# A decoder layer on one Trainium2 core: the query turned at the end of a step into a convolution bank, another order on GpSimd, all slot sums on TensorE, three result arrays, full expert blocks first

## The chip, the cores and the metric

The kernel runs on one core of a Trainium2 chip (trn2). A core has TensorE (PE, matrix products into PSUM banks), VectorE (DVE), ScalarE (ACT), GpSimd (POOL) and SyncE (SP, which here issues most DMA transfers); they run side by side, each works its own list of instructions in order, and semaphores tie them together. The metric is the device time of one execution in microseconds (us), lower is better.

## What is computed

One decoder layer over 16 batches of 128 tokens with 256 channels: latent attention, a long causal convolution that mixes the context with the query, and a mixture of experts. The attention is left alone by the change. What matters:

```python
    x = x + _L0_attn_ref(_layernorm(x, axis=-1), ...)
    x = x + _L0_xattn_ref(ctx_2048, ctx_2048, _layernorm(x, axis=-1), ssm_kernel, D, 8)
    x = x + _L0_ffn_ref(_layernorm(x, axis=-1), gate_w, w13, w2, sw13, sw2)

    # _L0_xattn_ref: 16 heads of 8 channels, L = 256
    kv = jnp.einsum('bhil,bhjl->bijhl', k_, v_)
    y = irfft(rfft(kv, n=2 * L) * rfft(ssm_kernel, n=2 * L))[..., :L]     # a causal convolution
    out = y + kv * D
    out = jnp.einsum('bijhl,bhil->bjhl', out, q_)

    # _L0_ffn_ref: 16 experts, each token goes to 6, hidden width 176; two shared halves see all tokens
    scores = softmax(x @ gate_w.T); topk_w, topk_ids = top_k(scores, 6); topk_w /= topk_w.sum(-1)
    out = sum over experts e of c_e * swiglu_e(x)  +  swiglu_shared(x)
```

## The kernel before

It has three stages that follow each other.

**Attention** (`batch` in each engine's part): 16 batches, software-pipelined, about 12.9 us each. Meanwhile GpSimd splits the expert weights into two parts each for products of fp32 quality, and SyncE loads weights, x and residuals. Two arrays in DRAM that gather expert results are prepared here: `routed_odd` (`acc` in the code) is filled with zeros by one DMA (line 456), and 128 spare rows of the output too.

**Steps** (`all_steps`, line 386): 16 tiles, one for each head (128 tokens each: 16 batches by 8 rows), in 18 steps. In step s, tile `cur` = s is convolved and mixed, tile `x` = s-1 is normalised and gated, tile `sh` = s-2 goes through the shared experts and is scattered, and the query and the context products of `nx` = s+1 are prepared. Steps 3 to 12 run in a hardware loop on all engines but GpSimd and hold registers for semaphore values; the others are written out. On TensorE (`step`, line 1510 on) the pieces of a step are: `conv` 0 and 1, `rank`, `up` twice, `conv` 2, `turn_x3`, `turn_q` (a transpose of the normalised query `xq`, which lies in `lent_rest`, into the bank of `down`), `conv` 3, `add_slots` of half 0, `gate`, `turn_h`, `down`, `add_slots` of half 1. `conv` 0 and 2 use the first convolution bank, 1 and 3 the second. VectorE multiplies each convolution's result with the query into nine slots per half (`mix` 0 to 3), adds slots 4 to 7 onto 0 to 3 (`pair_slots`, line 1031), and TensorE adds the five slots that are left by matmuls with the identity (`add_slots`, line 1430). `make_x3` adds the residual, `norm_x3` normalises (line 1047), `q_statistics`, `norm_q` (line 997) and `toep_diag` prepare the next tile. ScalarE copies the turned query (`take_qT`), rounds and does the exponent and SiLU, with a table load for each change of function. GpSimd computes reciprocal roots for both normalisations (`rstd_of`, lines 628 and 630), makes the context products (`make_kv`, line 382, two halves per tile) and issues six indirect scatters per tile that put the rows into the regions of their experts (`scatter`, line 647, three and three).

**Blocks** (`all_blocks`): VectorE and TensorE make a table (`make_table`, `turn_table`, `read_table`) of which 128-row block of which expert comes when; the kernel is built for the most blocks there can be, 111, and unused ones read spare rows. After the last tile SyncE writes one block of padding behind each expert's rows (16 DMAs, line 516), one spare block (line 517), waits for all of them, and loads the blocks (line 511) into a ring of 8 buffers `x_blk`. TensorE turns a block two steps ahead, multiplies up, turns the hidden rows, multiplies down; ScalarE copies the result to one of 4 `y_out`; GpSimd adds it by an indirect accumulating DMA (line 677) to the output for even blocks and to `routed_odd` for odd ones, since two such DMAs into one array must not overlap. A block's row buffer is free when its own scatter has landed, as the row numbers lie in it. At the end one accumulating DMA of 2 MB (line 681) adds `routed_odd` to the output.

Each engine's program is in the order of its `step` functions; an instruction whose semaphore is not there holds all that stand behind it on its engine.

## Times and profile before

| | us |
|---|---|
| median of 3 runs | 926.62 (925.06 to 932.99) |
| the profiled execution | 931.83 |
| its span, first to last instruction | 930.0 |
| its mean granted TensorE clock | 0.856 of full |

Busy time over the span of the profiled execution: TensorE 696.8 us (75%), its weight loads 614.7, VectorE 530.0 (57%), ScalarE 379.4 (41%), GpSimd 455.1 (49%). In 40 equal slices the page shows the tenths of busy time and of the granted TensorE clock (slices of 23.25 us):

```profile
PE   4899999997556666666666666749888888898860
POOL 6544555453234444444444444615566666666660
PEclk9999999999777777777777777759999999999995
DMA  3432323221111111111111111284667666777664
```

The first ten slices are the attention, the fifteen that follow the steps, the rest the blocks. A busy share says little by itself where the stages have different limits: what counts is which wait ends last in a step or in a block. The page's chain of waits, followed back from the last instruction, names that. "Idle before" in a row is the time that the engine stood still just ahead of the instruction, and the name behind the arrow is what ended it.

### The profile page before, as it was taken

The page shows a single profiled execution, that of the slowest core. Times are in us where ns is not written, and L with a number is a line of the kernel's source. Part 1 is how long each engine was busy: PE and PEld are TensorE (multiplying, and loading weights), DVE is VectorE, ACT ScalarE, POOL GpSimd, SP SyncE. Part 2 cuts the span into 40 slices and gives each one's busy share as a digit, 9 for nine tenths or more (in the row PEclk, how much of TensorE's full clock was granted, in tenths as well). Part 3 has the DMA queues.
Part 4 walks back from the last instruction along what each step waited for, and adds up shares of the span by engine and source line. Part 5 has one row for each costly group of instructions (what it writes and reads, how often), then busy time and mean ns, then how long its engine had stood idle before and what let it go on. Part 6 is the DMA issues. An engine that isn't in the chain of part 4 may idle for free.

```text
span 930.0 us, 16159 instructions
## 1 busy us (share of the span) xinstructions
PE 696.8 (75%) x4328; PEld 614.7 (66%) x4343; DVE 530.0 (57%) x1613; ACT 379.4 (41%) x1052; POOL 455.1 (49%) x494
## 2 busy tenths in 40 slices
PE   4899999997556666666666666749888888898860
PEld 3888888886345555555555555738788778887860
DVE  4799888986555555555555545615445455554530
ACT  3677777774012222222222222315455555555540
POOL 6544555453234444444444444615566666666660
PEclk9999999999777777777777777759999999999995
DMA  3432323221111111111111111284667666777664
GB/s 123 145 95 88 93 65 94 83 83 57 31 39 62 63 61 61 61 62 61 58 59 58 60 59 39 102 175 73 103 104 115 111 110 110 111 114 109 115 82 96
DMA packets 64929, 78.82 MB, mean 85 GB/s; under 512 B 7793, under 2 KB 59249, under 8 KB 64625
## 3 DMA queue, kind: packets, MB, share of 16 engines
q1 hardware_dynamic: 44016, 48.15, 19.0%
q0 software_dynamic: 20864, 30.08, 18.7%
q8 instruction: 25, 0.41, 0.2%
q14 instruction: 24, 0.19, 0.1%
HBM read 41.30 MB, written 38.99 MB: 86 GB/s over the span
## 4 chain that ended last, share of the span: by engine, by line
PE 41%; DMA 26%; DVE 10%; POOL 9%; issue 8%; ACT 3%; SPq 1%; POOLq 0%; DVEq 0%; ACTq 0%
DMA routed_odd<-scratch 14%; DMA out_x<-scratch 8%; PE bank L1430 7%; PE bank L1421 7%; PE bank L1330 4%; POOL routed_rows L647 4%; PE bank L1306 3%; DVE lent_rest L997 3%; POOL scratch L382 2%; PE bank L1344 2%; DMA scratch<-routed_rows 2%; POOL rstd L630 2%; PE bank L1313 2%; PE bank L1276 2%; DVE keys_split L900 2%
## 5 line engine op out<-in xcount | busy, mean ns | idle before, releaser
L677 POOL DMA_INDIRECT out_x<-scratch x56 | 86.9, 1552 | 64.0 <-ACT scratch L834 27.6
L677 POOL DMA_INDIRECT routed_odd<-scratch x55 | 85.5, 1555 | 62.0 <-DMA routed_odd<-scratch 46.0
L647 POOL DMA_INDIRECT routed_rows<-scratch,slots x96 | 97.8, 1019 | 27.2 <-issue 27.2
L1097 DVE SCALAR_TENSOR_TENSOR scratch<-scratch,bank 128x176 f32<-128x176 f32 x111 | 44.2, 398 | 116.9 <-ACT scratch L818 116.9
L1249 PE MATMUL bank<-wu_hi,xT_hi 128*128 (+1 forms) x286 | 97.2, 340 | 4.9 <-DVE xT_lo L1221 4.3
L1250 PE MATMUL bank<-wu_lo,xT_hi 128*128 (+1 forms) x286 | 94.4, 330 | 0.0
L1251 PE MATMUL bank<-wu_hi,xT_lo 128*128 (+1 forms) x286 | 94.1, 329 | 0.0
L1407 PE MATMUL bank<-ident,lent_rest 128*128 128x128 f32 x32 | 10.9, 444 | 103.7 <-DVE lent_rest L997 103.7
L628 POOL TENSOR_TENSOR ve<-x_mv,eps 128x1 f32<-128x1 f32 x16 | 3.0, 186 | 171.9 <-DVE x_mv L989 171.9
L1421 PE MATMUL bank<-scratch 128*128 128x256 f32 (+1 forms) x192 | 84.2, 576 | 0.1
L729 ACT ACTIVATE scratch<-bank,nmax 128x128 f32<-128x128 f32 x256 | 72.0, 391 | 18.1 <-DVE nmax L927 17.8
L1407 PEld LDWEIGHTS bank<-ident,lent_rest 128*128 128x128 f32 x32 | 4.6, 200 | 108.4 <-DVE lent_rest L997 98.9
L1551 PE MATMUL bank<-ident,scratch 128*128 128x128 f32 x222 | 46.8, 295 | 39.0 <-DMA scratch<-routed_rows 38.4
L1430 PEld LDWEIGHTS bank<-ident,scratch 128*128 128x128 f32 x320 | 68.2, 309 | 11.1 <-issue 9.1
L1022 DVE TENSOR_TENSOR scratch<-bank,lent_rest 128x256 f32<-128x256 f32 x64 | 31.2, 487 | 71.7 <-PE bank L1421 68.1
L1471 PE MATMUL bank<-wd_hi,hT_hi 128*128 (+1 forms) x143 | 53.7, 376 | 22.6 <-DVE hT_lo L1110 22.4
L1430 PE MATMUL bank<-ident,scratch 128*128 128x128 f32 x320 | 68.9, 394 | 1.2 <-DVE scratch L1031 1.2
L818 ACT ACTIVATE scratch<-bank 128x176 f32<-128x176 f32 x111 | 35.3, 318 | 76.6 <-PE bank L1251 76.6
L1330 PEld LDWEIGHTS bank<-scratch 128*128 128x128 f32 x512 | 63.7, 192 | 1.9 <-issue 1.2
L1221 DVE TENSOR_TENSOR xT_lo<-bank,xT_hi 128x256 fp32r<-128x256 f32 x111 | 46.5, 419 | 29.1 <-ACT xT_hi L827 29.0
L1330 PE MATMUL bank<-scratch 128*128 128x17 f32 x512 | 62.0, 254 | 1.0 <-DVE scratch L920 1.0
L827 ACT CAST xT_hi<-bank 128x256 fp32r<-128x256 f32 x111 | 41.7, 376 | 46.3 <-PE bank L1551 45.5
(185 smaller groups left out, 2023.5 us busy)
## 6 DMA issues: line engine op xcount, KB each, us to landing
scratch<-routed_rows SPq DMA_DIRECT2D x111, 136.5 KB, 2.5
scratch<-in_w_up SPq DMA_DIRECT2D x16, 396.0 KB, 3.3
scratch<-in_w_dn SPq DMA_DIRECT2D x16, 288.0 KB, 3.9
scratch<-in_x SPq DMA_DIRECT2D x32, 128.0 KB, 2.1
scratch<-in_ctx_t SPq DMA_DIRECT2D x16, 192.0 KB, 2.4
routed_rows<-pad_row SPq DMA_DIRECT2D x17, 136.5 KB, 6.7
routed_odd<-pad_row SPq DMA_DIRECT2D x1, 2176.0 KB, 9.1
scratch<-in_toep SPq DMA_DIRECT2D x16, 128.5 KB, 2.4
```

The costliest lines, as they stand in the source:

```text
L647: g.indirect_dma_start(xs, bass.IndirectOffsetOnAxis(ap=slots[:, t.p * 8 + k:t.p * 8 + k + 1], axis=0), rows[t.p], None).then_inc(x_scatte ...
L677: g.indirect_dma_start(acc if b % 2 else out_rows, bass.IndirectOffsetOnAxis(ap=ids, axis=0), y_out[b % 4], None, compute_op=ALU.add).then ...
L729: ins = a.activation(probs[:, (s % 8) * P:(s % 8 + 1) * P], score_b[r][:, (s % 4) * P:(s % 4 + 1) * P], ACT.Exp, bias=nmax[:, s:s + 1])
L1221: v.tensor_tensor(xT_lo[b % 2][:, :, :], xb_b[b % 2][:, 0:D].rearrange("p (c n) -> p c n", c=DC), xT_hi[b % 2][:, :, :].bitcast(F32), ALU. ...
L1249: mm(out_ap, s_hi, m_hi, start=first, stop=False, skip_group_check=True)
L1250: mm(out_ap, s_hi, m_lo, start=False, stop=False, skip_group_check=True)
L1251: return mm(out_ap, s_lo, m_hi, start=False, stop=last, skip_group_check=True)
L1330: ins = mm(pv_b[:, o:o + DH + 1], probsT[:, q:q + P], vals[:, h, :], start=True, stop=True)
L1421: ins = mm(conv_b[u % 2][:, 0:cols], toep_in[t.p][:, (lc - mc) * P:(lc - mc + 1) * P], kv[t.p][:, o:o + cols], start=(mc == 0), stop=(mc = ...
L1430: ins = mm(sums[:, lc * P:(lc + 1) * P], z[lc][:, s * GP:(s + 1) * GP], ident[:, :], start=(s == SUMMED[0]), stop=(s == SUMMED[-1]), skip_ ...
L1471: mm(dst, hi, wd_hi[:, cols], start=begin, stop=False, skip_group_check=True)
L1551: ins = nc.tensor.transpose(xb_b[b % 2][:, c * P:(c + 1) * P], x_blk[b % AHEAD][:, c * P:(c + 1) * P], ident[:, :])
```

## The change

In the steps:
- TensorE: `turn_q` moves from behind `turn_x3` to behind `down`, and writes to the first convolution bank instead of the bank of `down`; it waits until `mix` 2 has read that bank, and `conv` 0 waits until ScalarE has copied the query. `add_slots` of half 0 moves ahead of `conv` 3, and both halves add nine slots instead of five.
- VectorE: `pair_slots` is gone, `norm_q` and `toep_diag` move behind `rest_h`. ScalarE: `take_qT` comes last.
- GpSimd: the first `make_kv` leads the step, the second comes after the last scatter.
- The hardware loop goes; all steps are written out, and `hold` (a small memset that stood ahead of some waits in the loop) with it.

In the blocks: three result arrays (the output, `routed_sum1`, `routed_sum2`) in turn, so there is a second zero fill in the attention and a second 2 MB sum at the end, one after the other. The table first lists up to 96 full blocks, then one last, partly filled block of each of the 16 experts in fixed order: 112 blocks. The loads of full blocks no longer wait for the padding, which only block 96 on needs; the spare block is written before the steps.

```diff
-NBLK = (TOKENS * TOP + E * (P - 1)) // P
+FULL = TOKENS * TOP // P
+NBLK = FULL + E
+ARRAYS = 3
-        turned_q = down_b[:, 0:D]
+        turned_q = conv_b[0][:, 0:D]
...
@@ sync
+            for a in accs:
+                rows_of = a.rearrange("(q p) c -> p q c", p=P)
+                sp.dma_start(rows_of, pad_row[:, 0:D].unsqueeze(1).broadcast_to([P, (TOKENS + DUMP) // P, D])).then_inc(
+                    rows_cleared, 16)
...
-                wait(sp, y_added[b % 2], (b // 2 - AHEAD // 2 + 1) * 16)
+                if b >= AHEAD:
+                    sp.wait_ge(y_added[(b - AHEAD) % ARRAYS], ((b - AHEAD) // ARRAYS + 1) * 16)
+                if b == FULL:
+                    sp.wait_ge(rows_padded, 16 * E)
                 sp.dma_start(x_blk[b % AHEAD], xs[bass.ds(first, P), :]).then_inc(x_blk_loaded[b % AHEAD], 16)
...
-            sp.wait_ge(rows_padded, 16 * (E + 1))
+            sp.wait_ge(spare_padded, 16)
@@ gpsimd, step
+                if nx:
+                    make_kv(nx, 0)
                 if x:
                     rstd_of(x, x3_mv, x3_stats, x3_rstd, 1)
                 if sh:
                     scatter(sh, 0, 3)
                 if nx:
-                    make_kv(nx, 0)
                     rstd_of(nx, q_mv, q_stats, q_rstd, 0)
+                if sh:
+                    scatter(sh, 3, TOP)
                 if nx:
                     make_kv(nx, 1)
-                if sh:
-                    scatter(sh, 3, TOP)
...
-                wait(pool, y_added[b % 2], b // 2 * 16)
+                wait(pool, y_added[b % ARRAYS], b // ARRAYS * 16)
...
+            for i in range(1, ARRAYS):
+                pool.wait_ge(y_added[i], (NBLK + ARRAYS - 1 - i) // ARRAYS * 16)
+                g.dma_start(out_rows[0:TOKENS, :], accs[i - 1][0:TOKENS, :], accum_op=ALU.add,
+                            max_dma_last_dim=8192).then_inc(out_summed, 16)
+                pool.wait_ge(out_summed, 16 * i)
@@ vector, step
                 if cur:
-                    pair_slots(cur, 0)
                     mix(cur, 2)
                 if x:
                     rest_x3(x)
-                if nx:
-                    norm_q(nx)
-                    toep_diag(nx)
                 if cur:
                     mix(cur, 3)
                 if x:
                     gate_maximum(x)
                 if sh:
                     rest_h(sh)
-                if cur:
-                    pair_slots(cur, 1)
+                if nx:
+                    norm_q(nx)
+                    toep_diag(nx)
@@ tensor
-                wait(pe, out_made, t.n - 3)
+                wait(pe, conv_taken, t.n * 4 - 1)
...
+                if u == 0:
+                    pe.wait_ge(qT_ready, t.n + 1)
...
-                for s in SUMMED:
+                for s in range(SLOTS):
...
                 if x:
                     turn_x3(x)
-                if nx:
-                    turn_q(nx)
                 if cur:
+                    add_slots(cur, 0)
                     conv(cur, 3)
-                    add_slots(cur, 0)
                 if x:
                     gate(x)
                 if sh:
                     turn_h(sh)
                     down(sh)
+                if nx:
+                    turn_q(nx)
                 if cur:
                     add_slots(cur, 1)
```

TensorE's list before, in the middle of step 2 (line 1421 is a convolution, 1439 `turn_x3`, 1407 `turn_q`, 1430 `add_slots`, 1249 and 1250 the gate):

```order
L1421 MATMUL bank<-scratch 128x256 x2
L1439 MATMUL bank<-ident,scratch 128x128 x2
L1407 MATMUL bank<-ident,lent_rest 128x128 x2
L1421 MATMUL bank<-scratch 128x384 x2
L1430 MATMUL bank<-ident,scratch 128x128 x5
L1249 MATMUL bank<-gw_hi,xT_hi 128x16
```

The same place in the changed kernel (now line 1412 is a convolution, 1430 `turn_x3`, 1421 `add_slots`, 1238 the gate):

```order
L1412 MATMUL bank<-scratch 128x256 x2
L1430 MATMUL bank<-ident,scratch 128x128 x2
L1421 MATMUL bank<-ident,scratch 128x128 x9
L1412 MATMUL bank<-scratch 128x384 x2
L1238 MATMUL bank<-gw_hi,xT_hi 128x16
```

The turned query is gone from here, and the sums of half 0, nine instead of five, stand ahead of the last convolution. At the end of the same step, changed kernel (1465 and 1466 end `down`, 1396 is `turn_q`):

```order
L1465 MATMUL bank<-wd_rest,hT_hi 128x256
L1466 MATMUL bank<-wd_rest,hT_lo 128x256
L1396 MATMUL bank<-ident,lent_rest 128x128 x2
L1421 MATMUL bank<-ident,scratch 128x128 x9
L1412 MATMUL bank<-scratch 128x256
L1412 MATMUL bank<-scratch 128x384
```

There the query's turn now stands between `down` and the sums of half 1, with the next step's first two convolutions behind them.

GpSimd's list for step 3 before (lines 628 and 630 are the reciprocal root, of `x_mv` for `norm_x3` and of `q_mv` for `norm_q`; 647 a scatter, 382 half of `make_kv`):

```order
L628 TENSOR_TENSOR ve<-x_mv,eps 128x1
L630 TENSOR_TENSOR rstd<-ve,half_neg 128x1
L647 DMA routed_rows<-scratch,slots 34945x273 x3
L382 TENSOR_TENSOR scratch<-scratch 128x640
L628 TENSOR_TENSOR ve<-q_mv,eps 128x1
L630 TENSOR_TENSOR rstd<-ve,half_neg 128x1
L382 TENSOR_TENSOR scratch<-scratch 128x640
L647 DMA routed_rows<-scratch,slots 34945x273 x3
```

And in the changed kernel, from the last product of one step to the same place in the next (lines 627, 629, 646 and 380):

```order
L380 TENSOR_TENSOR scratch<-scratch 128x640 x2
L627 TENSOR_TENSOR ve<-x_mv,eps 128x1
L629 TENSOR_TENSOR rstd<-ve,half_neg 128x1
L646 DMA routed_rows<-scratch,slots 34945x273 x3
L627 TENSOR_TENSOR ve<-q_mv,eps 128x1
L629 TENSOR_TENSOR rstd<-ve,half_neg 128x1
L646 DMA routed_rows<-scratch,slots 34945x273 x3
L380 TENSOR_TENSOR scratch<-scratch 128x640 x2
```

The two products now stand together across the border of two steps, out of the way between the scatters and the query's root.

## Rows read from the trace of the kernel before

**Rows 1.** Chain of waits in order of time (start us, us, what): first convolutions of steps 2 and 15.

```profile
268.11 1.08 PE bank L1421 x4
...
575.62 1.43 PE bank L1421 x4
```

**Rows 2.** Timeline of TensorE (start, us, engine, line, operation, [idle before <-releaser]), steps 12 and 13.

```profile
524.04 0.38 PE L1471 MATMUL bank<-wd_hi,hT_hi 128*128 128x256 f32 x1 [1.40 <-DVE hT_lo L1110]
...
539.85 0.69 PE L1407 MATMUL bank<-ident,lent_rest 128*128 128x128 f32 x2 [6.91 <-DVE lent_rest L997]
```

**Rows 3.** Timeline of GpSimd in step 13.

```profile
532.19 1.16 POOL L647 DMA_INDIRECT routed_rows<-scratch,slots  x1 [0.20 <-issue]
...
535.90 1.50 POOL L382 TENSOR_TENSOR scratch<-scratch 128x640 f32<-128x640 f32 x1
...
538.17 1.48 POOL L382 TENSOR_TENSOR scratch<-scratch 128x640 f32<-128x640 f32 x1
```

**Rows 4.** Timeline of VectorE in step 13: norm_x3 and norm_q.

```profile
532.03 0.41 DVE L1047 TENSOR_SCALAR scratch<-scratch,x_mv,rstd 128x256 f32<-128x256 f32 x1 [0.18 <-POOL rstd L630]
...
538.22 1.58 DVE L997 TENSOR_SCALAR lent_rest<-scratch,q_mv,rstd 128x256 f32<-128x256 f32 x1 [2.61 <-POOL rstd L630]
```

**Rows 5.** Timeline of TensorE, first up matmuls of two blocks.

```profile
630.48 0.32 PE L1249 MATMUL bank<-wu_hi,xT_hi 128*128 x1
...
632.46 0.32 PE L1249 MATMUL bank<-wu_hi,xT_hi 128*128 x1
```

**Rows 6.** Line 677, the accumulating scatters (duration ns min/median/max, first and last start).

```profile
L677 POOL DMA_INDIRECT out_x<-scratch x56: 1542/1550/1633, 631.9 to 905.8; - x56
...
DMA to landing us min/median/max: 3.5/4.0/5.6
```

**Rows 7.** Timeline of TensorE in step 15.

```profile
575.41 1.63 PE L1421 MATMUL bank<-scratch 128*128 128x256 f32 x4
...
580.53 1.46 PE L1421 MATMUL bank<-scratch 128*128 128x384 f32 x4
581.84 1.38 PE L1430 MATMUL bank<-ident,scratch 128*128 128x128 f32 x10
...
587.42 2.33 PE L1430 MATMUL bank<-ident,scratch 128*128 128x128 f32 x10
589.55 0.43 PE L1454 MATMUL bank<-mask,before 128*128 128x16 f32 x2
```

**Rows 8.** Line 511, loads of a block's rows.

```profile
DMA to landing us min/median/max: 2.0/2.5/4.0
```

**Rows 9.** Stretches (us, busy (x) of TensorE, in the last row of all engines, PEclk, DMA share, GB/s).

```profile
524.50:525.00 0.50, 0.50 (x7) 0.99 0.00 0
525.00:525.50 0.50, 0.50 (x5) 0.50 0.00 0
516.00:539.83 23.83, 15.51 (x72) 13.01 (x72) 12.12 (x44) 5.07 (x10) 10.59 (x13) 0.71 0.20 61
```

**Rows 10.** DMA issues on the page (xcount, KB each, us to landing): the zero fill.

```profile
routed_odd<-pad_row SPq DMA_DIRECT2D x1, 2176.0 KB, 9.1
```

**Rows 11.** Timeline of the attention: a load of x, and the use of its data.

```profile
46.14 0.35 SPq L417 DMA_DIRECT2D scratch<-in_x  x1
...
53.91 0.42 DVE L857 BATCH_NORM_STATS2 st<-scratch 128x6 f32<-128x256 f32 x1
```

**Rows 12.** Chain of waits at the change to the blocks.

```profile
612.64 7.00 DMA routed_rows<-pad_row
...
620.53 2.02 DMA scratch<-routed_rows
```

**Rows 13.** The stretch of the blocks (us, busy by engine, PEclk, DMA share, GB/s).

```profile
640.00:905.00 265.00, 229.37 (x1575) 212.35 (x1573) 131.66 (x416) 135.52 (x419) 166.13 (x107) 0.98 0.68 108
```

**Rows 14.** DMA issues: the last sum (xcount, KB, us to landing).

```profile
out_x<-routed_odd POOLq DMA_DIRECT2D x1, 2048.0 KB, 13.0
```

105 lines of the change are left out of this document (42 added, 63 removed).

## Prediction

> **What bounds the kernel now.** I read the stage table by stretches first, then the chain of waits in order of time, then the timeline of single steps and blocks. The kernel has three stages, and each has its own limit. Up to 231 us the attention runs with TensorE nearly always busy; the change leaves that stage alone but for one more zero fill. From 238 to 612 us come the 18 pipelined steps. In the chain of waits the first two convolutions of step 2 stand at 268.11 and those of step 15 at 575.62 [rows 1], so 13 steps (2 to 14) take 307.5 us, 23.65 us each. From 622 to 905 us come 111 blocks, and last one 2 MB sum.
>
> Inside a step the reader should see one long hole on TensorE: the turn of the next tile's query sat idle 6.91 us until `lent_rest` was written [rows 2]. Followed back: VectorE's `norm_q` started at 538.22 after 2.61 us idle and took 1.58 us; it waited for GpSimd's reciprocal root, which stood behind three scatters (first at 532.19) and a `make_kv` product of 1.50 us at 535.90 [rows 3, 4]. The 1.58 us is itself a collision: `make_kv`'s second half starts at 538.17 beside it, while the like instruction `norm_x3`, with no such product beside it, takes 0.41 us [rows 3, 4]. So each step pays queueing on GpSimd, then a blocked VectorE, then a TensorE that has the rest of the step queued behind the turn.
>
> In the blocks the limit is another. TensorE can do a block in 1.98 us (start to start of its first `up` matmul, 630.48 to 632.46, where nothing waited) [rows 5], but the 111 accumulating scatters start from 631.9 to 905.8, 2.49 us apart [rows 6]. Two arrays take turns, and a scatter into one may start only when the last into the same has landed: 4.0 us landing at the median [rows 6] and about 0.75 us to wait and issue makes 4.75 us for two blocks, near what is seen. TensorE's share of waiting is the echo of that.
>
> **The step, worked out.** Step 15 before has no next tile, so it has no turned query: it is nearly the new step. It runs from its first convolution at 575.41 to the rank matmul of the next at 589.55, 14.14 us [rows 7]. To it I add:
> - Convolution 3 stood beside VectorE's mixing; now the sums of half 0 come first and it stands behind them: its four instructions take 1.46 us [rows 7]. +1.46.
> - All nine slots on TensorE instead of five: each fp32 matmul is two instructions, so ten become 18 per half. Ten take 1.38 us at full clock and 2.33 us at half [rows 7], so eight more cost 1.1 or 1.9 us. I take half 0 at full and half 1 at half clock, as in step 15: +3.0.
> - The turn of the query with its hand-over, now after `down`: the pair is 0.69 us long at half clock [rows 2], its start-to-start less: +0.3. It finds `xq` ready: scatters and second root end long before.
> - VectorE loses `pair_slots` and gets the query statistics in the same place: 0.
> Sum 18.9 us. Against 23.65 that is 4.75 us for each of 13 steps: **-61.8 us**.
>
> Is anything else late then? GpSimd's own row is now product, root, 3 scatters, root, 3 scatters, product: from the first scatter to the product it needs 3.7 us for three (532.19 to 535.90 [rows 3]), so 2 x 3.7 + 2 x 1.5 + 2 x 0.8 = 12.0 us. The second product must be done before the next step's first convolution, and the next context load waits for it: issue and landing 2.8 us (my estimate from row loads landing in 2.5 us [rows 8]) close a loop of 15 us. Below 18.9, so it is covered; were TensorE faster than 15 us, this would be the limit. If `norm_q` meets that product it takes up to 1.6 us, under `down`: 0. The first convolution now waits for `qT_ready`, with the conv matmuls, rank and `up` queued behind it; ScalarE copies during the 18 sum instructions, so 0, and if that cover were gone 0.6 us a step. The query's table order on ScalarE (exponent first) is under `down` too. Fully written-out steps drop the loop's register work: 0, bounded by 0 and -0.5 us a step.
>
> The clock is the open term. Before, TensorE idled 1.40 us ahead of `down` at 524.04, and the granted clock fell from 0.99 to 0.50 at 525.0 [rows 2, 9]. The new step keeps that gap and has another of up to 2 us ahead of the sums of half 0. If neither costs clock: half 1 saves 0.8 and the slow first convolutions about 1.1, so 17.0 us. If both do: conv 3, gate and half 0 run at half clock too, +2.6, so 21.5 us. These are the ends.
>
> The Trainium skill, page "TensorE: Matmul & The Clock Gate" (section "Loop structure matters more than you think"), says that matmul work kept dense, with only VectorE work between, stays at full clock; by it the step would be 17.0 us and the sum 24.7 us lower. The row of 1.40 us idle speaks against it here, so I go by the row.
>
> **Edges of the steps.** Step 0 waits little for its neighbour's query before; it now pays the extra sums and a late convolution 3: +1. Step 1 before was hit by the collision on `norm_x3`: -2. Steps 15 to 17 pay conv 3 and the extra sums with no query wait to win back, part of it under the scatters: +2.5. Together **+1.5**; bounds -2 and +6.
>
> **Second zero fill.** The first lands in 9.1 us [rows 10]; the load of x issued behind it at 46.14 is used at 53.91 [rows 11]. A second one delays that load by at most 9.1 us, against 7.8 us less about 2 us of landing. **+1**; bounds 0 and 5.
>
> **Into the blocks.** Before, the spare pad went last (issued 612.64, 7.00 us), and the first load was issued at 620.53 [rows 12]. Now the loads wait only for the last scatters and the table, but enter the queue behind 16 pads. I take **-2.5**; bounds 0 and -6. One more link in the table is 0.2 us, hidden behind the scatters.
>
> **The blocks.** With three arrays the turn-taking gives 4.75/3 = 1.6 us. GpSimd needs 1.55 us each plus 0.3, 1.85 [rows 6]; TensorE 1.98. What comes next is the ring of eight row buffers: `down` of a block ends at the end of step b+2; +0.7 to copy and issue, +4.0 to land, +0.4 for SyncE, +2.5 for the load [rows 6, 8], and the turn of block b+8 stands 0.6 into step b+6, 3.6 steps later. 7.6/3.6 = 2.1 us. The engines' share is 0.68 now [rows 13], so 1.69 us of 16 engines per block; at 2.1 us it is 0.8, and landings will stretch a little. I take 2.2; ends 2.0 (TensorE) and 2.49 (nothing won). There are 112 blocks, so 111 gaps x 2.2 = 244.2 against 273.9: **-29.7**.
>
> The skill's page "DMA: Bandwidth & Descriptors" (section "Issuing engines are not separate DMA queues") says that GpSimd's and SyncE's transfers run on the same 16 engines and interleave; by it a third scatter in flight lengthens the others, which is the mechanism of the third rival below.
>
> **The last sums.** One 2 MB sum lands 13.0 us after its issue [rows 14]. The second waits for the first: 13.0 + 0.3. **+13.3**, hidden by nothing; if it overlapped at all it would be less, but its wait forbids that.
>
> **Sum.** -61.8 + 1.5 + 1.0 - 2.5 - 29.7 + 13.3 = -78.2 us. The profiled execution took 931.8 us (span 930.0), so it would take 853.6. The median of the runs is 926.6, 5.2 lower; taking that, **848 us**.
>
> **Rivals.**
> - *Clock kept full in the steps*, 17.0 us: 848 - 24.7 = 824. For: more work and less idle; against: 1.40 us idle cost it. 0.10.
> - *Clock lost twice a step*, 21.5 us: 848 + 33.8 = 882. For: two gaps; against: they do not always fall so that the clock drops. 0.18.
> - *Blocks not faster*, 2.49 us: row ring and shared DMA engines stretch the landings as fast as the array turns free them: 848 + 32 = 880. For: landings reach 5.6 us already [rows 6]; against: share 0.68. 0.14.
> - *Slower than before*: the steps run at half clock throughout. A step's matmuls are busy 15.51 us at a mean clock of 0.71 [rows 9], 11.0 us at full; with 16 more sums 13.2, at half 26.4, plus 3.4 us of gaps, 29.8 us: 848 + 142 = 990. It decides from a step of 18.9 + 78.2/13 = 24.9 us on. Against: before, even with a 7 us hole the clock comes back each step. 0.03.
> - *The reorder wins nothing* because GpSimd's row still holds the step (kv behind late context loads): it needs 15 us, so unlikely; 848 + 61.8 = 910. 0.05.
> - The forecast, step 17.9 to 20.5 and blocks 2.1 to 2.35: 0.50.
>
> Range 820 to 890; it leaves out the half-clock case, the reorder that wins nothing, and clock lost twice together with slow blocks. About 1% is what a measurement of this kernel can tell from no change. Faster 0.95, within 1% 0.02, slower 0.03.
>
> **What would show it.** The turn of the query stands after `down` with nearly no idle; steps 2 to 14 are 18.9 us apart in the chain; clock near 0.8 in the steps; GpSimd waits at the end of a step, not TensorE; accumulating scatters 2.2 us apart with SyncE waiting less for them; two POOL sums 13.3 us apart at the end. It is wrong if TensorE's longest waits in a step are elsewhere than ahead of `down` and of the first sums, or if the scatters land in over 5 us.

## The result, and the profile after

| | before | after |
|---|---|---|
| median, us | 929.81 (925.06 to 933.15, 4 runs) | 799.47 (796.65 to 809.9, 4 runs) |
| ratio | | 0.8587 (95% interval 0.853 to 0.8645) |
| profiled execution, its span, us | 931.83, 930.0 | 801.70, 800.0 |
| mean granted TensorE clock | 0.856 | 0.931 |

The direction was right and the size was not: 848 was predicted, and 799.5 lies 20 us below the range. One of the four executions, 809.9, was a slow one: the fast ones of the changed kernel took 796.65 to 801.70 us (median 797.2), and ratios and comparisons below go by fast ones. These are two of the rows of the page of the changed kernel in 40 slices (now 20 us each); steps 0 to 14 fill slices 13 to 24.

```profile
PE   3899999999957898898989887498999999999910
PEclk9999999999968999989999997599999999999975
```

TensorE stood at 6 tenths through the steps before and stands at 7 to 9 now, with the clock at 8 to 9 where it was 7. The answer to [rows 1], in the chain of waits in order of time:

```profile
265.13 1.08 PE bank L1412 x4
...
468.68 1.08 PE bank L1412 x4
```

Steps 2 to 14 take 203.55 us, 15.66 each, where they took 23.65. The whole difference of the spans, cut at the same places in both traces:

| stretch | before | after | change | predicted |
|---|---|---|---|---|
| start to first convolution | 238.2 | 240.8 | +2.6 | +1.0 |
| steps 0 and 1 | 29.9 | 24.3 | -5.5 | -1 |
| steps 2 to 14 | 307.5 | 203.6 | -104.0 | -61.8 |
| step 15 to the first load of a block | 44.9 | 41.5 | -3.4 | 0 (+2.5 - 2.5) |
| first load to first accumulating scatter | 11.4 | 12.4 | +1.1 | 0 |
| first to last accumulating scatter | 273.9 | 243.2 | -30.7 | -29.7 |
| last scatter to the end | 24.2 | 34.2 | +10.0 | +13.3 |
| sum | 930.0 | 800.0 | -130 | -78.2 |

So of the 52 us that the sum was short, 42 lie in the 13 steps. Every other stretch, the three arrays included, was within 5 us.

One step in the timeline of TensorE of the changed kernel (start, us, engine, line; in brackets the idle time before and what ended it). It answers to [rows 2] and [rows 7]:

```profile
426.12 0.45 PE L1430 MATMUL bank<-ident,scratch 128*128 128x128 f32 x2 [0.34 <-DVE scratch L1041]
426.40 2.17 PE L1421 MATMUL bank<-ident,scratch 128*128 128x128 f32 x18
428.41 1.46 PE L1412 MATMUL bank<-scratch 128*128 128x384 f32 x4
...
430.29 0.66 PE L1457 MATMUL bank<-ident,scratch 128*128 128x128 f32 x4
432.34 0.38 PE L1462 MATMUL bank<-wd_hi,hT_hi 128*128 128x256 f32 x1 [1.40 <-DVE hT_lo L1101]
```

The turn of x3, the 18 sum instructions of half 0, convolution 3, the gate, the turn of h: they follow one another. The turn of the query stands behind `down` with no idle ahead of it, and the hole of 6.91 us of [rows 2] is gone. The sums of half 0 do not wait at all, where the prediction had a second gap. What is left is the 1.40 us ahead of `down`, unchanged, and 0.3 to 0.7 us ahead of the turn of x3.

What that gap does to the clock is seen in stretches (us; busy of PE, PEld, DVE, ACT, POOL; granted clock; DMA share; GB/s). The first two are two whole steps. The third lies behind the gap in the first of them, which ends at 416.21, and the last behind the gap of the second, which ends at 432.34:

```profile
409.50:425.60 16.10, 14.21 (x88) 12.85 (x88) 11.53 (x39) 5.07 (x10) 10.59 (x12) 0.89 0.24 82
425.60:440.50 14.90, 12.99 (x89) 11.28 (x88) 11.10 (x39) 5.07 (x10) 10.59 (x13) 1.00 0.34 104
...
416.50:419.50 3.00, 3.00 (x17) 3.00 (x17) 2.46 (x6) 1.21 (x6) 2.67 (x3) 0.52 0.25 93
...
433.00:436.00 3.00, 3.00 (x28) 3.00 (x27) 2.56 (x7) 2.07 (x5) 2.46 (x2) 1.00 0.28 93
```

The same gap of 1.40 us is followed by some 3 us near half clock (1.2 GHz) in the first step and by full clock (2.4 GHz) in the second, and the first is 1.2 us longer. Counted from gap to gap, steps are either 14.9 or 16.1 to 16.3 us long, mostly in turn: between 290 and 450 us six of eleven such gaps are followed by slow sums (2.6 to 3.4 us in place of 2.17).

The accumulating scatters (line 675, durations in ns, first and last start; below it what GpSimd waited for ahead of them, us and times), which answer to [rows 6], and the 2 MB sums and the zero fills from the page, which answer to [rows 14] and [rows 10]:

```profile
L675 POOL DMA_INDIRECT routed_sum<-scratch x74: 1547/1558/1588, 524.5 to 764.0; - x74
L675 POOL DMA_INDIRECT out_x<-scratch x38: 1554/1558/1632, 522.6 to 765.8; - x38
...
  ACT scratch L835: 79.9, 85
  DMA routed_sum<-scratch: 7.0, 16
```

```profile
routed_sum<-pad_row SPq DMA_DIRECT2D x2, 2176.0 KB, 11.9
...
out_x<-routed_sum POOLq DMA_DIRECT2D x2, 2048.0 KB, 12.7
```

They are 2.19 us apart (243.2 / 111), and GpSimd waits for ScalarE's copy of the result, no longer for the scatter before: the turn-taking is gone as a limit. The last lines of the chain show the two sums, one behind the other:

```profile
771.28 12.79 DMA out_x<-routed_sum
...
784.36 0.90 POOL out_x L680
```

### The profile page after: what moved, and what is told of

The parts are those of the page before. It is cut to its first block, busy times and chain, and to the rows that moved or that the text cites. A ratio compares the mean times of both kernels' runs of the same rounds, so it can differ in the third digit from the quotient of the medians.

```text
span 800.0 us, 16121 instructions
## 1 busy us (share of the span) xinstructions
PE 672.3 (84%) x4614; PEld 607.4 (76%) x4614; DVE 513.4 (64%) x1536; ACT 378.8 (47%) x1056; POOL 458.2 (57%) x496
## 4 chain that ended last, share of the span: by engine, by line
PE 28%; DMA 14%; POOL 12%; issue 8%; DVE 3%; ACT 1%; SPq 0%; POOLq 0%; DVEq 0%
PE bank L1421 6%; POOL routed_rows L646 5%; DMA scratch<-routed_rows 4%; DMA out_x<-scratch 3%; PE bank L1412 3%; DMA routed_sum<-scratch 3%; PE bank L1238 2%; PE bank L1240 2%; PE bank L1239 2%; POOL routed_sum L675 2%; PE bank L1541 2%; POOL scratch L380 2%; PE bank L1457 2%; DMA out_x<-routed_sum 2%; DMA scratch<-in_ctx_t 2%
## 5 line engine op out<-in xcount | busy, mean ns | idle before, releaser
L675 POOL DMA_INDIRECT routed_sum<-scratch x74 | 115.2, 1557 | 46.8 <-ACT scratch L835 40.6
L675 POOL DMA_INDIRECT out_x<-scratch x38 | 59.3, 1560 | 44.4 <-ACT scratch L835 39.3
L1421 PE MATMUL bank<-ident,scratch 128*128 128x128 f32 x576 | 77.3, 294 | 0.0
L1421 PEld LDWEIGHTS bank<-ident,scratch 128*128 128x128 f32 x576 | 75.6, 212 | 0.2
L380 POOL TENSOR_TENSOR scratch<-scratch 128x640 f32<-128x640 f32 x32 | 48.0, 1502 | 38.5 <-DMA scratch<-in_ctx_t 38.2
L1412 PE MATMUL bank<-scratch 128*128 128x256 f32 (+1 forms) x192 | 61.6, 446 | 1.2 <-ACT lent_rest L781 0.7
L1541 PE MATMUL bank<-ident,scratch 128*128 128x128 f32 x224 | 45.6, 287 | 17.5 <-DMA scratch<-routed_rows 17.0
L1238 PEld LDWEIGHTS bank<-wu_hi,xT_hi 128*128 128x128 f32 x288 | 55.2, 192 | 5.2 <-issue 5.1
L1240 PEld LDWEIGHTS bank<-wu_hi,xT_lo 128*128 128x128 f32 x288 | 55.3, 192 | 0.0
L1239 PEld LDWEIGHTS bank<-wu_lo,xT_hi 128*128 128x128 f32 x288 | 55.3, 192 | 0.0
L1457 PE MATMUL bank<-ident,scratch 128*128 128x128 f32 x288 | 53.5, 276 | 1.5 <-DVE scratch L1087 1.3
```

What stands on the lines that cost most here:

```text
L380: return eng.tensor_tensor(dst.rearrange("p (d g) -> p d g", d=OFFS), once, windows(c, OFFS), ALU.mult)
L675: g.indirect_dma_start(targets[b % ARRAYS], bass.IndirectOffsetOnAxis(ap=ids, axis=0), y_out[b % Y_BUFS], None, compute_op=ALU.add).then_i ...
L1238: mm(out_ap, s_hi, m_hi, start=first, stop=False, skip_group_check=True)
L1239: mm(out_ap, s_hi, m_lo, start=False, stop=False, skip_group_check=True)
L1240: return mm(out_ap, s_lo, m_hi, start=False, stop=last, skip_group_check=True)
L1412: ins = mm(conv_b[u % 2][:, 0:cols], toep_in[t.p][:, (lc - mc) * P:(lc - mc + 1) * P], kv[t.p][:, o:o + cols], start=(mc == 0), stop=(mc = ...
```

## The experiments

Each is one edit on the changed kernel unless told otherwise. All ran in the company of the kernel before: 931.24 us (runs 1, 2, 6 and 10 below), 932.23 (3 to 5 and 7), 929.20 (8, 9 and 11), 931.33 (12). "Step" is the mean period of steps 2 to 14, read from the starts of `norm_x3` or of the convolutions (the two agree within 0.02 us but in experiment 4, 17.09 and 17.20). It comes from the one traced execution of each kernel, and executions differ: 796.65 and 801.70 us are both of the changed kernel, 0.4 us a step if all of it lay in the 13 steps.

| kernel | us (lowest to highest) | ratio to before (95%) | step |
|---|---|---|---|
| changed | 799.47 (796.65 to 809.9) | 0.8587 (0.853, 0.8645) | 15.66 |
| 1 sums of half 0 wait for mixture 2 | 831.17 (828.76 to 837.91) | 0.895 (0.8891, 0.9009) | 17.03 |
| 2 GpSimd's old order | 794.37 (792.2 to 797.14) | 0.8552 (0.8513, 0.8591) | 14.69 |
| 3 query's turn back | 876.4 (875.16 to 876.83) | 0.9392 (0.9372, 0.9412) | 20.44 |
| 4 slots summed in pairs again | 830.65 (827.32 to 832.38) | 0.8912 (0.8889, 0.8934) | 17.09 |
| 5 two arrays | 818.05 (814.0 to 820.04) | 0.8766 (0.8731, 0.8802) | 15.68 |
| 6 query's turn and GpSimd's order back | 919.86 (916.73 to 928.16) | 0.9887 (0.9856, 0.9919) | 23.82 |
| 7 ring of 12 | 779.12 (777.27 to 780.17) | 0.8347 (0.8326, 0.8369) | 15.47 |
| 8 ring of 12 and GpSimd's old order | 769.54 (768.74 to 771.13) | 0.8274 (0.8242, 0.8306) | 14.69 |
| 9 as 8, query turned ahead of `down` | 793.63 (792.2 to 796.13) | 0.8534 (0.8498, 0.857) | 16.73 |
| 10 two context buffers | 804.8 (800.97 to 809.48) | 0.8654 (0.8619, 0.8689) | 15.53 |
| 11 mask ahead of the subtraction | 796.65 (795.85 to 802.66) | 0.858 (0.8533, 0.8628) | 15.42 |
| 12 query in VectorE's own wait | 790.98 (788.67 to 793.5) | 0.8484 (0.8422, 0.8546) | 16.77 |

### 1. The wait that the prediction had assumed

```diff
-                pe.wait_ge(conv_taken, t.n * 4 + 2 * lc + 2)
+                pe.wait_ge(conv_taken, t.n * 4 + (4 if lc else 3))
```

> The changed kernel, but the slot sums of half 0 wait until mix 2 is done as well, the dependency that my prediction had laid out; they only need mixes 0 and 1. Theory A (the step was faster than forecast because half 0's sums really run beside mix 2): TensorE idles some 1.9 us more ahead of these sums, part of it comes with a lost clock, steps go from 15.7 to 17.5 to 18.5 us, total 825 to 845. Theory B (the layout of the step was right and only the clock came out better): no difference, 797 to 805.

Measured: 831.2 us, step 17.03. The group of waits between 300 and 460 us (engine, line, what it waited for: us, times, longest), in which there was no such line before this edit:

```profile
PE bank L1421 <- DVE scratch L1026: 16.0, 9, 1.9
```

and the same place in the timeline, a second gap in each step:

```profile
414.67 2.28 PE L1421 MATMUL bank<-ident,scratch 128*128 128x128 f32 x18 [1.82 <-DVE scratch L1026]
```

Half 0's slots come from the products of convolutions 0 and 1. So the sums wait for mixtures 0 and 1 alone, and in the changed kernel they run while VectorE still takes the query's statistics and mixture 2. With the wait that I had laid out the step is 1.37 us longer; the time is in theory A's range and the step just below it. It is also 17.0, not 18.9: even with both gaps the mean clock from 300 to 460 us is 0.96. Two of its steps, from one gap ahead of `down` to the next, without and with a fall of the clock:

```profile
369.83:386.43 16.60, 13.29 (x89) 11.32 (x89) 10.80 (x40) 5.07 (x11) 10.69 (x13) 1.00 0.28 87
402.86:420.71 17.85, 14.63 (x88) 12.90 (x88) 10.60 (x40) 5.07 (x11) 10.55 (x13) 0.90 0.25 81
```

Without a fall a step is 16.4 to 16.6 us here and 14.9 in the changed kernel, so without a fall of the clock the layout is worth 1.6 us. The forecast for this layout at full clock was 17.0, some 0.5 too much. What is left of the miss is the clock: 1.9 us a step were set down for it, and in the changed kernel it takes 0.8 (15.66 less 14.9).

### 2. GpSimd's order undone

```diff
-                if nx:
-                    make_kv(nx, 0)
                 if x:
                     rstd_of(x, x3_mv, x3_stats, x3_rstd, 1)
                 if sh:
                     scatter(sh, 0, 3)
                 if nx:
+                    make_kv(nx, 0)
                     rstd_of(nx, q_mv, q_stats, q_rstd, 0)
-                if sh:
-                    scatter(sh, 3, TOP)
                 if nx:
                     make_kv(nx, 1)
+                if sh:
+                    scatter(sh, 3, TOP)
```

> The changed kernel with GpSimd's old order (three scatters, both context products around the query's root, three scatters). Theory A (a step is now set by the loop of products, context load and six scatters on GpSimd, with TensorE just below): the context load is then hidden by the last three scatters and the query's root is late by 1.5 us, which its new place covers; 790 to 802. Theory B (the order on GpSimd is what the step gained from): the query is late again, steps 1.5 to 2.7 us longer, 820 to 840.

Measured: 794.4 us, step 14.69, as theory A had it: about 3 us less than the changed kernel's 797.2, and 9.5 less by the spans of the two traces. The intervals of the two ratios overlap, so this pair alone does not show a difference. Experiments 7 and 8 are the same pair with a longer ring, 779.1 and 769.5 us with no overlap (0.7 to 0.8 us a step). So the new order on GpSimd is worth nothing once the query is turned late; it costs a little. In the changed kernel the second product of one tile and the first of the next are neighbours on GpSimd and share one buffer for the context, and the load between them is waited for (first row; 2.5 us each). Here that row is missing, and the waits ahead of the turn of x3 (second row, changed kernel) are gone too, and the mean clock there is 0.97 in place of 0.94. Both parts show in the steps: without a fall of the clock they are 14.2 us in place of 14.9, and three of eleven gaps ahead of `down` are followed by a fall in place of six:

```profile
POOL scratch L380 <- DMA scratch<-in_ctx_t: 25.3, 10, 2.6
...
PE bank L1430 <- DVE scratch L1041: 5.5, 11, 0.7
```

### 3. The query's turn back, alone

With it go the bank (that of `down` again), VectorE's `norm_q` and `toep_diag` (behind `rest_x3`) and ScalarE's `take_qT`.

```diff
                 if x:
                     turn_x3(x)
+                if nx:
+                    turn_q(nx)
                 if cur:
                     add_slots(cur, 0)
...
                     down(sh)
-                if nx:
-                    turn_q(nx)
```

> Undone: the place of the query's turn. It goes back to right behind the turn of x3, ahead of the sums of half 0, into the bank of down, with VectorE's normalisation behind the rest of x3. The other three parts (GpSimd's order, 18 sum instructions a half on TensorE, three arrays with full blocks first) stay as in the changed kernel. Theory A (the early turn made TensorE stop for the normalised query in every step, and the stop also cost the clock for the sums and convolution 3 behind it; that stop was nearly all of the step's gain): the step goes from 15.66 us back to 22 to 24, 13 x 7 = 90 us more, 875 to 905 us. The kernel with both this and GpSimd's order undone gave 919.9 us and a step of 23.8. Rival B (GpSimd's order is what brings the query's root in time, and the place alone costs little): the step stays under 19 us and the time under 845. Between them, with the new order on GpSimd the root is ready earlier, and the stop is shorter: step 20.8, 870 us.

Measured: 876.4 us, step 20.44: the case between the two theories, within 0.4 us a step. The hole is back, shorter than in [rows 2], since the root no longer stands behind a product and `norm_q` meets none (0.41 us in place of 1.58 in [rows 4]). Timelines of TensorE and VectorE of this kernel:

```profile
405.88 0.44 PE L1396 MATMUL bank<-ident,lent_rest 128*128 128x128 f32 x2 [4.34 <-DVE lent_rest L997]
406.16 3.70 PE L1421 MATMUL bank<-ident,scratch 128*128 128x128 f32 x18
```

```profile
405.41 0.41 DVE L997 TENSOR_SCALAR lent_rest<-scratch,q_mv,rstd 128x256 f32<-128x256 f32 x1 [1.88 <-POOL rstd L629]
```

The 18 sums behind the hole take 3.59 to 4.00 us in all of the eight steps between 290 and 450 us, in place of 2.17 in the changed kernel: that is what the hole costs in clock.

### 6. Both back

Experiments 2 and 3 together, so that all that is left of the change in the steps is the nine slots summed on TensorE, the sums of half 0 ahead of convolution 3, and the written-out steps.

> The changed kernel with the query's turn, its normalisation and its copy at their old places and in the old bank, and GpSimd's old order; nine sums and unrolled steps stay. If the 6.9 us hole at the query's turn was the whole story of the step, it comes back: steps about 23 us, 905 to 925. If the written-out loop or the missing pairing gave part of it, steps stay under 21 us, below 880.

Measured: 919.9 us, step 23.82, against 23.65 before. Read with 2 and 3 the two reorders are a table: query early, GpSimd's old order 23.82, new order 20.44; query late, old order 14.69, new order 15.66. With the query early the new order on GpSimd saves 3.4 us a step, and with the query late it costs 1.0 in these traces (0.7 by the medians of experiments 7 and 8). The late turn saves 4.8 us with the new order and 9.1 with the old. It is the change in the steps; GpSimd's order is the weaker of two cures for the same hole.

### 4. The slots in pairs again

```diff
-                for s in range(SLOTS):
+                for s in SUMMED:
...
+            def pair_slots(t, lc):
+                v.tensor_tensor(z[lc][:, 0:4 * GP], z[lc][:, 0:4 * GP], z[lc][:, 4 * GP:8 * GP],
+                                ALU.add).then_inc(slots_paired, 1)
```

> Undone: the slot sums on TensorE alone. VectorE again adds arrays 4 to 7 to 0 to 3 in pairs, 2 x 0.67 us a step, and TensorE sums five arrays, 10 instructions a half in place of 18. The rest is the changed kernel's. Theory A (TensorE's sums of half 0 now lie beside the statistics of the query and mixture 2 and cost nothing, and the loop over GpSimd's context products sets part of the step): the step moves by under 0.5 us either way, 793 to 806 us. Rival B (the sums lie on TensorE's path, as my forecast had them at 3.0 us a step for both halves): the step falls by 1.5 to 3 us and the time to 765 to 780. Rival C (VectorE's work sets the step): 1.34 us a step more, 817.

Measured: 830.7 us, step 17.09. None of the three theories had it. The direction is that of C, but the price is 1.43 us a step with 16 matmul instructions fewer on TensorE, where C had 1.34 without counting them. A group of lines, and a wait, both from 300 to 460 us (busy us, mean ns of one; idle before, and what ended it):

```profile
L1033 DVE TENSOR_TENSOR scratch<-scratch 128x512 f32<-128x512 f32 x18 | 17.0, 945 | 0.0
```

```profile
PE bank L1432 <- DVE scratch L1033: 16.9, 9, 2.0
```

TensorE waits 1.9 us a step for the pair sums: they are the last link ahead of the matmuls, where the single slots had been ready long before. The mean of a pair sum is 0.95 us, where I had 0.67 from before, and that of `norm_q` 1.04 in place of 0.40, and the mean clock is 0.88 in place of 0.94. The long pair sums are few: 14 of the 18 keep 0.66 to 0.68 us, and the four others (1.14 to 2.75) each overlap a GpSimd product, which is what lengthens such instructions in experiments 10 to 12. So part of the price, 0.5 us a step, hangs on where GpSimd's products lie; with its old order the pairs were not tried. By the medians the price is larger than by the trace, 33 us in all. Eight more matmul instructions a half on TensorE, which I had charged with 3.0 us a step, so save at least 1.4 in this kernel.

### 5 and 7. What sets the blocks

```diff
-ARRAYS = 3
+ARRAYS = 2
```

> Undone in part: two result arrays in place of three (the blocks go round over two, one final sum in place of two, one zero fill in place of two). Full blocks first stays. Theory A (what made the blocks shorter is that a block's accumulating scatter waits for the one of the block three before in place of two before): scatters come at 2.5 us in place of 2.19, 111 x 0.3 = 34 us more, less 13 for one final sum and 1 for the fill: 815 to 822 us. Rival B (the three arrays are not what sets the blocks; GpSimd's issues, ScalarE's evictions or the loads are): still 2.19 us a block, and 784 to 788 us.

Experiment 7 has the row buffers laid out anew in the same memory:

```diff
-AHEAD = 8
+AHEAD = 12
```

> Added to the changed kernel: a ring of 12 in place of 8 for the blocks' gathered weights, so the loads may run four blocks further ahead. Theory A (in the blocks TensorE waits 17 us for loads, and the 2.19 us a block between scatters over 111 blocks is above TensorE's 2.0 because of it): 2.02 to 2.08 us a block, 12 to 19 us less, 780 to 788 us. Rival B (the transfers' own rate or ScalarE's evictions set the 2.19): no change within 3 us, 796 to 802.

Measured: 818.1 and 779.1 us, theory A in both, with the second 1 us below its range. The scatters' line of the kernel with two arrays, then of that with the ring of 12:

```profile
L675 POOL DMA_INDIRECT out_x<-scratch x56: 1547/1555/1633, 520.8 to 792.3; - x56
L675 POOL DMA_INDIRECT routed_sum<-scratch x56: 1551/1557/1587, 522.7 to 794.3; - x56
...
  DMA routed_sum<-scratch: 63.1, 45
```

```profile
L677 POOL DMA_INDIRECT routed_sum<-scratch x74: 1547/1557/1587, 524.1 to 742.1; - x74
L677 POOL DMA_INDIRECT out_x<-scratch x38: 1553/1557/1631, 522.1 to 743.9; - x38
```

Two arrays: (794.3 - 520.8) / 111 = 2.46 us a block, with GpSimd waiting for the scatters' landing, as before the change (2.49 there: the full blocks first, which this kernel keeps, are worth little in the blocks). Three arrays and a ring of 12: (743.9 - 522.1) / 111 = 2.00 us, TensorE's own time in [rows 5]. TensorE's stretch from 530 to 740 us, changed kernel and then ring of 12:

```profile
530.00:740.00 210.00, 199.46 (x1426) 187.91 (x1425) 118.08 (x378) 120.40 (x380) 147.12 (x95) 1.00 0.75 124
```

```profile
530.00:740.00 210.00, 209.75 (x1567) 205.93 (x1566) 129.42 (x418) 129.41 (x419) 163.04 (x105) 1.00 0.83 133
```

The three limits of a block are now all measured: turns between two arrays 2.46, the ring of eight row buffers 2.19, TensorE 2.00. Three arrays had uncovered the ring. (What the expectation calls a ring for gathered weights is the ring of the blocks' rows.) The DMA engines are busy at 0.83 with the longer ring, and the scatters land no later (3.9 us at the median in both).

### 8. The best version

> Two edits together on the changed kernel: GpSimd's old order in a step (root of x3 first, both context products behind the scatters' first half) and the ring of 12 for the blocks. Alone they gave 794.4 (5 us less) and 779.1 (20 us less). Theory A (they act at different stages, the steps and the blocks, and add up): 799.5 - 5 - 20 = 774, with a range of 771 to 778, the steps at 14.7 us and the blocks at 2.03. Rival B (the ring in the same memory, or a changed meeting of GpSimd's and VectorE's work, gives one of them back): 778 to 785.

Measured: 769.5 us, some 4 us below theory A's 774 and 1.5 below its range. It beats the kernel before by 17% (ratio 0.8274) and the changed one by 28 us. The blocks are 2.00 us. Most steps are 14.2 us, every third or fourth is 15.8, and again they differ in the clock:

```profile
415.80:431.60 15.80, 14.40 (x90) 12.89 (x89) 10.38 (x40) 5.07 (x10) 10.65 (x12) 0.89 0.28 91
401.60:415.80 14.20, 12.54 (x88) 11.19 (x88) 9.90 (x40) 5.07 (x10) 10.38 (x12) 1.00 0.29 99
```

One fall of the clock is worth 1.6 us of a step here, and the only wait of over 0.3 us on TensorE in either step is the 1.40 us ahead of `down`. Between 290 and 450 us three of eleven such gaps are followed by slow sums.

### 9 and 12. Two tries to fill the last gap, both failed

Experiment 9 puts the turn of the query ahead of `down` on TensorE. Experiment 12 does the same on the kernel of experiment 7, with `norm_q` ahead of `rest_h` on VectorE, and on GpSimd one scatter of the last three ahead of the second product.

```diff
+                if nx:
+                    turn_q(nx)
                 if sh:
                     down(sh)
-                if nx:
-                    turn_q(nx)
```

> As the kernel with both edits, and besides the query's two turns stand ahead of the down projection in TensorE's order in place of behind it. In the changed kernel TensorE stands idle for 1.40 us ahead of down in every step, for ScalarE's rounding of h (0.59 us) and VectorE's low part (0.69 us), and the granted clock falls to half behind it in some of the steps. The query's normalised rows are there by then. Theory A (the turns, 0.44 to 0.63 us, fill part of the gap, and the shorter gap no longer costs the clock): 0.5 to 1.0 us less a step, 7 to 14 us below the kernel without it, 761 to 768. Rival B (VectorE's normalisation, which stands behind the rest of h, is not ready as early, and TensorE waits for it instead): within 2 us of the kernel without it. Rival C (VectorE's work, 11.3 of 14.7 us and chained, sets the step): no change.

> On the kernel with the ring of 12 (779.1 us): VectorE normalises the query ahead of the low part of h, in the 0.73 us for which it waits for ScalarE's rounding there; TensorE turns the query ahead of down, in its 1.40 us gap; and GpSimd issues one more scatter ahead of its second context product and two behind it, so that the product lies 1.3 us earlier and no longer meets the operations behind the replacement on VectorE, and the next context load has 2.5 us more. Theory A (the gap ahead of down is what still costs TensorE time and clock in a step, and the query's normalisation fits in VectorE's own wait because GpSimd's root is ready at 416.7 and VectorE free at 417.1): two gaps of about 0.4 us in place of one of 1.4, and less lost to the clock: steps of 13.7 to 14.3 us, 13 x 0.4 to 1.0 below the 769.5 of the kernel with both earlier edits, 756 to 765. Rival B (the normalisation or its root is late, or held by a product, and pushes the low part of h back): steps over 15 us and 775 or more. Rival C (VectorE's chained work sets the step by itself): steps as before, 14.7, and 767 to 772.

Measured: 793.6 and 791.0 us, steps of 16.73 and 16.77. In 9 TensorE waits for `norm_q`, because `rest_h`, ahead of which VectorE must first wait for ScalarE, is the very instruction behind which `norm_q` stands: I had overlooked that `rest_h` is the writer of `hT_lo`.

```profile
411.36 0.44 PE L1397 MATMUL bank<-ident,lent_rest 128*128 128x128 f32 x2 [2.55 <-DVE lent_rest L998]
...
412.96 3.64 PE L1422 MATMUL bank<-ident,scratch 128*128 128x128 f32 x18
```

The gap grows from 1.40 to 2.55 us, and the sums behind it are slow (2.5 to 3.8 us) in eight of ten steps: now the clock falls nearly each time. Experiment 9 is 24 us slower than the kernel without it, where rival B had 2. In 12 the normalisation has its place in VectorE's wait, but a product of GpSimd lies over it (VectorE, then GpSimd), and TensorE waits 2.41 us:

```profile
421.07 2.50 DVE L1001 TENSOR_SCALAR lent_rest<-scratch,q_mv,rstd 128x256 f32<-128x256 f32 x1
```

```profile
421.91 1.50 POOL L382 TENSOR_TENSOR scratch<-scratch 128x640 f32<-128x640 f32 x1
```

An instruction of 0.41 us takes 2.50 and ends 0.16 us behind the product. The mechanism is rival B's in both. Steps 2 and 3 of experiment 12 show the arrangement without such a meeting: there `norm_q` takes 0.41 us, the gap of 1.40 is two of 0.31 and 0.66, the clock stays at 1.00, and the steps are 13.9 and 14.2 us, as theory A had them. From step 4 on the product holds it. So the gap can be filled; a kernel that keeps the two apart in every step was not tried.

### 10 and 11. Who holds VectorE

In the changed kernel the subtraction of two arrays of 16 columns (line 1068) takes 1.84 us:

```profile
417.75 1.84 DVE L1068 TENSOR_TENSOR g_sel<-g_exp,g_rest 128x16 f32<-128x16 f32 x1
```

```profile
418.06 1.50 POOL L380 TENSOR_TENSOR scratch<-scratch 128x640 f32<-128x640 f32 x1
```

Experiment 10 gives the context a second buffer, so that two products can follow each other at once:

```diff
-        ctx_in = carve("b", DC * B * HW)
+        ctx_in = [carve("b", DC * B * HW), sb("ctx_in1", [P, DC * B * HW])[:, :]]
```

> The changed kernel with two buffers for the context, so that its load no longer waits for the last product of the step before. Theory A (GpSimd's loop through the context load sets the step): its 2.5 us waits for the load vanish, TensorE's own list (15 us) is left, steps 15.0 to 15.3, 788 to 796. Theory B (TensorE sets the step alone): 797 to 803.

Measured: 804.8 us, which neither theory had, and step 15.53. The wait for the context is gone, and the steps win next to nothing: the two products now lie back to back and the subtraction is held for both (VectorE, then GpSimd). The total is 7.6 us above the changed kernel's for another reason: in the trace the stretch of the scatters is 8.6 us longer, 2.27 us a block, where the other kernels with three arrays and the ring of eight have 2.19 to 2.24. What does that was not found.

```profile
403.34 3.27 DVE L1068 TENSOR_TENSOR g_sel<-g_exp,g_rest 128x16 f32<-128x16 f32 x1
```

```profile
403.63 1.50 POOL L380 TENSOR_TENSOR scratch<-ctx_in 128x640 f32<-128x640 f32 x1
405.06 1.50 POOL L380 TENSOR_TENSOR scratch<-scratch 128x640 f32<-128x640 f32 x1
```

Experiment 11 asks whether the two inputs are what matters: the mask is made first, from one array.

```diff
-                chain.link(v.tensor_tensor(g_sel[:, :], g_exp[:, 0:E], g_rest[:, 0:E], ALU.subtract))
-                v.tensor_scalar(mask[:, :], g_sel[:, :], 0.0, None, ALU.is_gt).then_inc(masked, 1)
+                v.tensor_scalar(mask[:, :], g_rest[:, 0:E], 0.0, None, ALU.is_le).then_inc(masked, 1)
+                chain.link(v.tensor_tensor(g_sel[:, :], g_exp[:, 0:E], g_rest[:, 0:E], ALU.subtract))
```

> One edit on the changed kernel: the mask of the chosen experts is computed from the array in which they were replaced by zero (one 16 column input, a test for not above zero) and ahead of the subtraction of two 16 column arrays, in place of behind it. The values are the same. Theory A (VectorE's operation with two inputs in SBUF is held for as long as GpSimd's product runs, one with a single input is not): the mask takes 0.17 us beside a running product, the subtraction behind it still 1.8 us and ends with the product; the time stays within 3 us of 799.5, since TensorE does not wait for the mask there. Rival B (any VectorE operation is held by the product): the mask itself takes 1.8 us and the subtraction 0.17. Rival C (the price belongs to the subtraction behind the replacement, not to GpSimd): the subtraction takes 1.8 us whether or not a product runs.

Measured: 796.7 us, within 3 us of the changed kernel as all had it; the rows decide, and theory A falls:

```profile
414.32 1.83 DVE L1068 TENSOR_SCALAR mask<-g_rest 128x16 f32<-128x16 f32 x1
416.06 0.16 DVE L1069 TENSOR_TENSOR g_sel<-g_exp,g_rest 128x16 f32<-128x16 f32 x1
```

```profile
414.61 1.50 POOL L380 TENSOR_TENSOR scratch<-scratch 128x640 f32<-128x640 f32 x1
```

The instruction with one input is held just the same, until the product is through, and the subtraction behind it is quick. C falls by the kernel of experiment 2, where no product lies there:

```profile
412.24 0.17 DVE L1067 TENSOR_TENSOR g_sel<-g_exp,g_rest 128x16 f32<-128x16 f32 x1
```

B as I had put it, any VectorE operation, goes too far. In the same kernel a mixture that reads a PSUM bank runs for its usual 0.56 us in the midst of a product (VectorE, then GpSimd):

```profile
422.39 0.56 DVE L1021 TENSOR_TENSOR scratch<-bank,lent_rest 128x384 f32<-128x384 f32 x1 [1.24 <-PE bank L1411]
```

```profile
422.02 1.51 POOL L380 TENSOR_TENSOR scratch<-scratch 128x640 f32<-128x640 f32 x1
```

All held instructions that I found have their tensors in SBUF alone. Not all of those are held: the statistics of a 128x256 tile (BATCH_NORM_STATS2) kept their usual time in all 17 cases beside a product. Which are held and which are not, by operation and by number of inputs, these runs don't settle.

## Why the prediction was wrong

By its own steps:

- **The hole and its cure.** Right. The 6.91 us were the query's normalisation behind GpSimd's row, and the late turn takes them away; putting both reorders back restores a step of 23.82 us (experiment 6), and putting the turn back alone one of 20.44 (experiment 3).
- **The step of 18.9 us: wrong, and most of the miss.** 15.66 was measured, 3.24 us less in each of 13 steps, 42 of 52 us. Three of its parts failed. First, the layout: "another of up to 2 us ahead of the sums of half 0" and step 15's order as a template supposed that these sums wait for mixture 2. The code's own wait is for mixtures 0 and 1. With the wait put in, the step is 17.03, 1.37 us more (1.6 where the clock does not fall, experiment 1). Second, the clock: I had taken half 0 at full and half 1 at half clock, with step 15's slow first convolutions, in every step, 1.9 us in all. The clock fell in about every second step, and that costs 0.8 on the mean: 1.1 of the miss. Third, some 0.5 us of the other terms: with my layout and no fall a step takes 16.4 to 16.6, not 17.0. That experiment 1 measures 17.03, the value that the prediction gave for "neither costs clock", is chance, as the clock does fall in some of its steps. I had named 17.0 as the lower end and a rival (824) at 0.10, too little; it was the nearest case, and still 25 us above what was measured.
- **The sums on TensorE, +3.0 us.** Wrong in sign when the pairs' own cost is counted. TensorE takes 2.17 us for 18 at full clock, where I had 2.5 (1.38 + 1.1), but the sums no longer stand behind a VectorE instruction; the pairs cost 1.43 us more a step than they save (experiment 4, with GpSimd's new order).
- **GpSimd's row, a loop of 15 us.** The size was right, and it mattered more than I said: at 15.66 us a step it is nearly the limit, not covered by 3.9 us, and the load of the context is waited for (2.5 us a step). The old order has no such wait and runs at 14.69 (experiment 2). Taking away the wait alone wins 0.13 a step (experiment 10); some 0.4 of the 0.97 is that the clock falls in six of eleven steps in place of three, and how the rest is shared between the held subtraction and the late root of x3 is open.
- **The clock behind the 1.40 us gap.** Half right. In the changed kernel the gap costs the clock in about every second step (0.89 against 1.00, 1.2 us). The Trainium skill, page "TensorE: Matmul & The Clock Gate" (section "Loop structure matters more than you think"), has matmuls stay at full clock when only VectorE's work stands between them; I had set the row of 1.40 us against it, and neither holds for all steps. By that page the step would have been 17.0 us and the time 824, nearer than mine.
- **Edges of the steps, -1 and +2.5.** Steps 0 and 1 gained 5.5 us and the end 3.4: no run takes these apart. With the fill (+2.6 for +1, within its bounds) and the first scatter (+1.1) against them, this is 5 us more of the miss.
- **The blocks, 2.2 us each: right,** 2.19 measured, and the mechanism is the one given. Two arrays give 2.46, and the ring of eight was what came next: with twelve it is 2.00, TensorE's bound. The last tenth was luck: the ring's loop came to 2.1, and I added 0.1 for landings that would stretch, but they did not (3.9 us at the median, 4.0 before).
- **The last sums, +13.3.** 13.1 us lie between the two issues (771.28 to 784.36), near the 13.3 worked out. The stretch grows by 10.0 alone: what follows the last landing took 2.9 us where it took 7.2 before, and the first sum was issued 5.5 us behind the last scatter in place of 4.0. No run was made on that.
- **The rivals.** Blocks not faster, clock lost twice a step, and a reorder that wins nothing did not happen. Nor did steps at half clock throughout: the mean granted clock rose from 0.856 to 0.931.

## What to carry to other kernels

When one engine's program is laid out anew, read each wait's threshold off the code before a measured step is used as a template: a wait that is not there was half of the step's error. Work moved from a helper engine to the bound engine can save time when it removes a link between the two, even if it adds instructions to the longest list; here 16 more matmul instructions a step saved 1.4 us, beside GpSimd's new order. And price one hole at a time in a table of both reorders (early or late, old or new): a cure that is worth 3.4 us alone can cost up to 1.0 beside the other one.

## What the hardware showed beyond what was expected

**The clock falls behind the same idle gap in some steps and not in others.** A gap of 1.40 us in work that is otherwise dense is followed by some 3 us near half clock in six of eleven steps of the changed kernel and in three of eleven of experiment 8, whose steps are 14.2 us without and 15.8 with such a fall. With 2.55 us of gap (experiment 9) it is eight of ten steps, and with 4.34 (experiment 3) eight of eight. In those same steps of experiment 3 the gap of 1.40 us ahead of `down` is never followed by slow sums. What decides it is not shown by these runs.

**VectorE's small instructions can wait for all of a GpSimd product.** Instructions of 0.17 us took 1.83 us with one product of 1.50 us beside them and 3.27 with two, and `norm_q`, 0.41 us, took up to 2.50. In each case they ended with the product, and of 1883 all-SBUF instructions of VectorE that had only a scatter of GpSimd beside them, in the steps of eleven of these traces, none took half as long again as its kind usually does. The record of a held instruction can start up to 0.86 us ahead of the product's, in the midst of the scatter before it: in experiment 12 `norm_q` starts 0.87 us ahead in step 3 and takes 0.41, and 0.86 us ahead in step 4 and takes 2.52. When the hold begins is open. The Trainium skill, page "SBUF — State Buffer" (section "Who interferes with whom"), calls the port pair that VectorE and GpSimd share an exclusive lock, which the one that issues first holds for its whole instruction while the other stands; the rows agree in the length of the stop, with 1.84 and 3.27 us. So whoever adds or moves a product on GpSimd should look at which all-SBUF instruction of VectorE lies there, and whether TensorE waits for it: in the changed kernel the held subtraction cost little, in experiment 12 the held normalisation was the step's longest wait, and its step is 1.3 us longer than that of experiment 7.
